# Two load queues that share a group's tiles by chunks of rows instead of by partition quadrants

## The edit

Of a group's four chunks SP now loads the first two and ScalarE the last two. Each queue goes through all four quadrants of a chunk, in the order 0, 2, 1, 3, before its next chunk. Sizes, count, targets, sources and semaphores of the transfers are the same; so are the waits ahead of them.

```diff
@@ load_half(queue, g, half) @@
-            for t in range(UT):
-                for q in (2 * half, 2 * half + 1):
+            for t in (2 * half, 2 * half + 1):
+                for q in (0, 2, 1, 3):
                     dst = a_full[q * Q:(q + 1) * Q, k, t * 4 * wide_k:(t + 1) * 4 * wide_k]
                     src = a_chunks[g.r // 4, g.r % 4, t, g.cols[0] // 4, q]
                     queue.dma_start(dst.rearrange("p (w k) -> p w k", w=4),
                                     src[:, :, at:at + wide_k]).then_inc(chunk_loaded[k][t], 16)
```

## The computation

```python
# x: 8192 x 128, adj: 8192 x 8192, all float32
def layer0(X, A, w, W_agg):
    agg = relu((A @ X) @ W_agg)
    s = sigmoid(w)[:, None]
    return s * agg + (1.0 - s) * X

def layer1(X, A, weight):
    A_norm = A / A.sum(axis=1, keepdims=True)
    return relu(A_norm @ (X @ weight)) + 1e-4

x = layernorm(x + layer0(x, adj, w, W_agg))
x = layernorm(x + layer1(x, adj, weight))
```

## Where the time went without the edit

| | |
|---|---|
| time, median of 3 | 1793.75 us |
| the profiled execution: time / span | 1793.28 us / 1791.2 us |
| TensorE matmul (PE) busy | 1677.7 us, 94% |
| VectorE (DVE) busy | 1262.9 us, 71% |
| ScalarE (ACT) / GpSimd (POOL) busy | 301.5 us, 17% / 575.2 us, 32% |
| moved by DMA | 428.82 MB, mean 239 GB/s |
| loads of `adj`, 128 KB, issue to landing, median | SP 5.2 us, ACT 6.0 us |
| the chain that ended last | PE 76%, DMA 11%, ACT's queue 6% |

### Profiler output for the unedited kernel

How to read it: one execution, slowest core, us unless ns; L and a number is a source line. 1 busy time by engine, 2 the same in 40 slices (tenths; PEclk the granted TensorE clock), 3 DMA queues, 4 the chain that set the end, 5 groups by cost and what they waited for, 6 DMA issues and landing times.

```text
span 1791.2 us, 17027 instructions
## 1 busy us (share of the span) xinstructions
PE 1677.7 (94%) x5312; PEld 988.4 (55%) x5312; DVE 1262.9 (71%) x1085; ACT 301.5 (17%) x401; POOL 575.2 (32%) x906
## 2 busy tenths in 40 slices
PE   5589999999999999999999999999899989999985
PEld 2234455555666677677777777775344444344442
DVE  3466767767877778788787878786667656666664
ACT  0000001111221223223233333331000000000000
POOL 0021331240340422404041423183154364444433
PEclk9799999999999999999999999999999999999998
DMA  9999999989988978978787677778999999999993
GB/s 225 207 271 282 302 266 253 262 236 256 244 238 229 241 216 220 241 190 236 203 214 209 184 201 186 194 188 230 265 262 296 285 278 290 255 291 289 263 292 85
DMA packets 483882, 428.82 MB, mean 239 GB/s; under 512 B 62224, under 2 KB 480912, under 8 KB 483792
## 3 DMA queue, kind: packets, MB, share of 16 engines
q1 hardware_dynamic: 240192, 210.08, 45.2%
q10 hardware_dynamic: 239280, 205.85, 42.9%
q0 software_dynamic: 4320, 11.80, 2.0%
HBM read 419.40 MB, written 8.13 MB: 239 GB/s over the span
## 4 chain that ended last, share of the span: by engine, by line
PE 76%; DMA 11%; ACTq 6%; DVE 2%; issue 2%; SPq 1%; POOL 1%; ACT 0%; POOLq 0%
PE acc L296 56%; PE acc_z L296 19%; DMA a_full<-adj 11%; ACTq L270 4%; PE fin L342 2%; ACTq L399 2%; DVE a_full L421 1%; SPq L270 1%; DVE a_lo L426 1%; DMA x_full<-x 1%; DVE agg L451 0%; SPq L279 0%; POOL sq L235 0%; DMA y_out<-y 0%; ACT act_out L387 0%
## 5 line engine op out<-in xcount | busy, mean ns | idle before, releaser
L421 DVE STREAM_TRANSPOSE a_full<-a_full 128x1024 f32<-128x1024 f32 (+1 forms) x800 | 969.2, 1217 | 456.9 <-DMA a_full<-adj 454.7
L296 PE MATMUL acc<-a_full,x_full 128*128 128x512 f32 x2176 | 963.5, 601 | 68.2 <-DVE a_full L421 32.5
L296 PEld LDWEIGHTS acc<-a_full,x_full 128*128 128x128 f32 x2176 | 415.5, 193 | 579.5 <-issue 510.5
L359 ACT ACTIVATE a_hi<-a_full 128x1024 fp32r<-128x1024 f32 x240 | 248.6, 1058 | 578.9 <-PE acc L296 274.7
L426 DVE TENSOR_TENSOR a_lo<-a_full,a_hi 128x1024 fp32r<-128x1024 f32 x240 | 307.7, 1282 | 50.7 <-ACT a_hi L359 49.2
L524 POOL DMA_DIRECT2D partial<-part x15 | 10.0, 666 | 633.7 <-ACT part L373 633.7
L296 PE MATMUL acc<-a_hi,x_lo 128*128 128x512 f32 x480 | 201.6, 420 | 2.3 <-ACT a_hi L359 2.3
L296 PE MATMUL acc_z<-a_lo,z_hi 128*128 128x512 f32 x480 | 193.7, 404 | 3.4 <-DVE a_lo L426 3.3
L296 PE MATMUL acc<-a_lo,x_hi 128*128 128x512 f32 x480 | 192.4, 401 | 0.0
L296 PE MATMUL acc_z<-a_hi,z_lo 128*128 128x512 f32 x480 | 192.3, 401 | 0.0
L296 PE MATMUL acc_z<-a_hi,z_hi 128*128 128x512 f32 x480 | 192.0, 400 | 0.0
(11 more groups left out here) (59 smaller groups left out, 531.2 us busy)
## 6 DMA issues: line engine op xcount, KB each, us to landing
a_full<-adj SPq DMA_DIRECT2D x1536, 128.0 KB, 5.2
a_full<-adj ACTq DMA_DIRECT2D x1536, 128.0 KB, 6.0
x_full<-x SPq DMA_DIRECT2D x64, 64.0 KB, 7.6
a_full<-adj SPq DMA_DIRECT2D x64, 64.0 KB, 3.9
a_full<-adj ACTq DMA_DIRECT2D x64, 64.0 KB, 4.3
partial<-part POOLq DMA_DIRECT2D x15, 256.0 KB, 5.8
part<-partial POOLq DMA_DIRECT2D x15, 256.0 KB, 6.3
y_out<-y POOLq DMA_DIRECT2D x60, 64.0 KB, 4.9
```

What stands on the lines that cost most here:

```text
L296: return nc.tensor.matmul(dst, left, right, start=start, stop=False, skip_group_check=True)
L359: nc.scalar.activation(a_hi[:, pair % NHI], pair_of(a_full, unit), ACT.Copy).then_inc(hi_done, 1)
L421: nc.vector.transpose(place, place).then_inc(turned, 1)
```

## A guess before measuring

TensorE was taken to bound the middle and loads the last 500 us. First and last group's 5 us, less 2 to 3 us and any queue lead, plus 1 us for refills, gave about +3 us: 1797 us, range 1784 to 1813.

## Timing with the edit

The edit cost 13.9% of the run time.

The kernel became slower: 2044.27 us, median of four executions (2035.85 to 2045.61), against 1793.19 us before, now from four executions too; the ratio is 1.1387, 95% interval 1.1355 to 1.142. The profiled execution has a span of 2043.6 us, 252.4 us more than before.

A forecast was written before the change was run, and what follows sets the result against it.

The forecast's parts named there:

- three turns instead of one would follow the last landing: At each group's end: turns of chunks 1, 2, 3 follow it, 3 x 1.25 us instead of 1.25, 2.5 us later for TensorE.
- should be hidden: In the steady stream, three buffers were to hide the 2.5 us by which TensorE gets a group later.
- show at the first and last group only: At those two groups: 2 x 2.5 = 5 us, less what one queue's lead hides, less 2 to 3 us.
- refills after ends of blocks: Refilling after job ends was to add 1 us.
- The budget of three group times: In the steady stream: three buffers give about 3 x 7.9 = 23.7 us a loop, enough to hide later turns.
- issue without a gap: In the steady stream: the load queues were taken to issue without pause, 35 issues in 32.4 us.
- have slack: In the middle: TensorE busy 99.8 to 100%, DMA share 0.72 to 0.84, so loads were taken to have room.
- another 6 us or more: In the loaded phases: both queues writing one quadrant at once could stall issues, +1%; chance of slower 0.40.
- The other side: In the 500 us loaded phase: transfers 2% quicker, 10 us, so about 1784 us; chance of faster 0.26.

## Looking back

### Why the prediction was wrong

The prediction was about +3 us, 1797 us; the kernel took 2044.27 us, 14% longer than before. The main cause is a pair, about equal in size. First, both queues now write into the same half of the partitions for much of the time, so every packet takes longer: with nothing but the targets moved in this way in the old kernel it took 1933.0 us, and a packet 63.9 ns instead of 52.7 ns. Second, the chunks become complete in pairs at the half and at the end of a group, so three turns follow the last landing: with nothing but VectorE's waits set to that order the old kernel took 1933.4 us, with packets of 53.1 ns. Each alone costs about 140 us; together they would sum to 281.6 us, and the change lost 252.4 us of span.

- That three turns instead of one would follow the last landing was right; the trace shows one turn of 1.25 us and then three in 3.50 us.
- That this "should be hidden" by three buffers in the steady stream, and show at the first and last group only, is the first step that failed. In one stretch of the second pass, inside a row block, it is hidden (7.95 us from group to group, about as before), but with the later turns alone the second pass lost 53.6 us over 16 row blocks, 3.3 us each, where 1 us in all had been put down for refills after ends of blocks. There TensorE's waits for turns grew from 8.7 to 31.7 us, most of it where a new row block begins, its waits for VectorE's copies and sums of finished row blocks from 34.1 to 42.9 us, and its matmul records by 21 us at a lower granted clock (0.92 instead of 0.96). The budget of three group times was never set against a sum of what a buffer goes through. Two of its readings were off as well: the three times give 8.0 us a group and not 7.9, and the queue did not issue without a gap, as a row of the queue hides its waits. In 32 us there (1452 to 1484 us of the old kernel) SP's queue waited five times, 14.8 us in all, for TensorE to give a buffer free.
- That loads "have slack" in the middle was read from a DMA share of 0.72 to 0.84, and taken as safety. A share tells of throughput, not of when a chunk is there. With the later turns alone the middle (7th to 16th row block) lost 51.7 us, at a DMA share of 0.76 between 600 and 800 us. VectorE, in order, waits for a landing before a turn and holds back the difference that TensorE needs for a group already loaded: 4.39 us of VectorE's wait became 2.04 us of TensorE's in one place, and TensorE's idle time before that product rose from 3.4 to 35.6 us in this run (10.6 us with the targets moved alone), and to 51.4 us in the changed kernel.
- That both queues would write the same quadrant at once was named as a risk and priced at "another 6 us or more", with no row behind the price. This is the second step that failed, a term put far too small. What counts is the half and not the quadrant: with the targets moved in the old kernel one queue wrote quadrant 0 while the other wrote 1, then 2 beside 3, so that they shared a half and never a quadrant, and that alone cost 139 us. With both queues in the straight order 0, 1, 2, 3, which keeps them longer in one half, the time is 2126.9 us and a packet takes 69.2 ns. By the Trainium skill, SBUF — State Buffer, section "Door 1: The DMA port swizzle", partitions 0 to 63 reach only the eight even ports and 64 to 127 the eight odd ones, about 218 GB/s for eight. The runs agree in kind: quadrants 0 and 1 against 2 and 3 is the split that matters, and the straight order ran at 218 to 224 GB/s in two loaded windows; with the targets moved, where each queue changes the half at every transfer, it was 241 to 247 GB/s in windows at the same place, and with a half for each queue, in the old kernel, 267 to 282 GB/s. No run here shows a port itself.
- The other side, transfers 2% quicker because all quadrants pass through each queue, did not come about: packets became 21% slower.

What follows on TensorE adds up: of the 252.4 us of span, 174.7 us are idle time, and 77.7 us are matmul records that grew longer, at a mean granted clock of 0.948 instead of 0.98 of 2.4 GHz. In one place the trace shows the clock fall behind a wait: with the later turns alone, after TensorE had waited 2.04 us, it was 0.54 for the next 3 us, and 1.00 again from 4 us on.

Giving the two queues opposite orders (2, 0, 3, 1 beside 0, 2, 1, 3) brought the changed kernel back only to 1984.85 us, with 60.2 ns a packet. The turns stay late there. Why the packets stay 7.6 ns longer than in the old kernel is open: ScalarE's own work does not keep the queues out of step, as its first issue of a group lay within 0.5 us of SP's in 92% of the groups. In the old split each queue has its own half, 0 and 1 or 2 and 3, so that no order in time has to hold, and with that split a packet took 53.1 ns even when the turns were late. Of the 191 us that stay, the later turns alone cost 140 us in the old kernel, and reading rows of two chunks at once 22 us, for a reason that stays open too.

### What to carry to other kernels

When two queues load one tile in transfers of 32 partitions, give each a fixed half of the partitions (0 to 63, 64 to 127), as in the old kernel here, rather than an order in time, and let both work on the same piece, so that pieces become complete one after the other in the order in which they are used. Before such a change, work out for each consumer in order when its piece is complete, and what else in that engine's stream stands behind the wait. A DMA share below 1 is no proof that later landings are free, and a full one hides whether the packets are slow: compare packet time, that is share x span x 16 / packets.

### What the runs showed of the hardware that was not expected

A packet of the same loads (mean over both queues, mostly 1 KB, 32 partitions a transfer) takes 52.7 ns while each of the two queues keeps to its own half of the partitions, 63.9 ns where both go through the quadrants 0, 2, 1, 3 or where SP writes 0, 2 and ScalarE 1, 3, and 69.2 ns where both go through 0, 1, 2, 3. The sources did not matter for it: with the source rows of one queue moved alone, a packet took 53.3 ns. And what gives time back lies in the targets, not in the order of the reads: with ScalarE going through the opposite order in the changed kernel, with its targets alone or with its reads and targets together, a packet took 60.6 and 60.2 ns and the kernel 1981.68 and 1984.85 us.
